# First batch alone through the layer norm, weight residue on VectorE, identity transposes on TensorE ahead of the first rows

**Trace summary.** The page is one execution under the profiler, slowest core; times in us unless marked ns, Lnnn a source line. Parts: engine busy times, 40 slices in busy tenths (PEclk is TensorE's granted clock), DMA queues, the critical chain, the costliest instruction groups (busy, mean ns, idle before and its releaser), DMA issues.

```text
span 889.3 us, 18807 instructions
## 1 busy us (share of the span) xinstructions
PE 851.5 (96%) x6660; PEld 712.1 (80%) x6660; DVE 593.0 (67%) x1627; ACT 478.8 (54%) x1568; POOL 357.4 (40%) x304
## 2 busy tenths in 40 slices
PE   4999999999999999899999999999999999999997
PEld 4889999999998888687666656677777768899997
DVE  6577777777774385632656776766677654488887
ACT  3665665656562022334887782666666565533332
POOL 2234333433430010003556595767776664620000
PEclk9999999999999999999999999999999999999999
DMA  4112011120224103410000000000200110000000
GB/s 139 34 34 67 32 56 41 32 65 32 69 108 154 71 1 128 180 36 1 1 1 2 1 2 1 1 1 1 95 1 7 42 49 1 1 2 13 13 12 12
DMA packets 12378, 34.20 MB, mean 38 GB/s; under 512 B 2810, under 2 KB 7866, under 8 KB 11298
## 3 DMA queue, kind: packets, MB, share of 16 engines
q1 hardware_dynamic: 12322, 33.47, 10.9%
HBM read 32.41 MB, written 1.05 MB: 38 GB/s over the span
## 4 chain that ended last, share of the span: by engine, by line
PE 78%; DVE 9%; ACT 4%; POOL 4%; issue 3%; DMA 1%; SPq 0%; DVEq 0%; POOLq 0%
PE bank L1950 15%; PE bank L2379 6%; PE bank L2492 6%; PE bank L2066 6%; PE bank L1962 5%; PE bank L2418 4%; PE bank L2450 3%; PE bank L2442 3%; PE bank L2573 3%; PE bank L2431 3%; PE bank L1973 3%; PE bank L2196 2%; PE bank L2003 2%; PE bank L1988 2%; PE bank L2338 2%
## 5 line engine op out<-in xcount | busy, mean ns | idle before, releaser
L714 POOL TENSOR_TENSOR norm<-norm,half 128x8 f32<-128x8 f32 x32 | 52.6, 1644 | 133.9 <-DVE norm L939 133.9
L1950 PE MATMUL bank<-W_hi,H_hi 128*128 128x384 f32 x256 | 94.5, 369 | 1.7 <-DVE H_lo L923 0.7
L810 POOL TENSOR_TENSOR work<-work,l_rc 128x512 f32<-128x512 f32 x64 | 65.4, 1045 | 61.7 <-DVE l_rc L1303 61.7
L1950 PE MATMUL bank<-W_lo,H_hi 128*128 128x384 f32 x256 | 86.8, 339 | 0.0
L1950 PE MATMUL bank<-W_hi,H_lo 128*128 128x384 f32 x256 | 86.6, 338 | 0.0
L1785 ACT ACTIVATE work<-bank,l_nm 128x256 f32<-128x256 f32 x128 | 59.0, 473 | 41.5 <-DVE l_nm L1297 41.1
L766 POOL TENSOR_TENSOR work<-work,a_rc 128x512 f32<-128x512 f32 x64 | 65.4, 1043 | 39.3 <-DVE a_rc L1233 39.1
L1527 ACT ACTIVATE sq_out<-work 128x128 f32<-128x128 f32 x128 | 38.6, 303 | 55.4 <-DVE work L988 53.1
L1297 DVE TENSOR_REDUCE l_nm<-bank 128x2 f32<-128x512 f32 x64 | 41.2, 686 | 38.2 <-PE bank L2431 38.2
L691 POOL TENSOR_TENSOR ln_r<-ln_var,half 128x2 f32<-128x2 f32 x24 | 16.8, 700 | 123.7 <-DVE ln_var L890 123.5
L1229 DVE TENSOR_REDUCE a_nm<-bank 128x2 f32<-128x512 f32 x64 | 42.9, 674 | 33.4 <-PE bank L2325 33.2
(11 more groups left out here) (277 smaller groups left out, 2556.6 us busy)
## 6 DMA issues: line engine op xcount, KB each, us to landing
HN<-in_w_head SPq DMA_DIRECT2D x14, 512.0 KB, 3.3
work<-in_qkv_b SPq DMA_DIRECT2D x16, 192.0 KB, 3.5
o_w<-in_o_w SPq DMA_DIRECT2D x1, 2048.0 KB, 10.6
big<-in_wq SPq DMA_DIRECT2D x1, 2048.0 KB, 11.8
o_w<-in_wo_T SPq DMA_DIRECT2D x1, 2048.0 KB, 16.9
big<-in_e_gu SPq DMA_DIRECT2D x1, 2048.0 KB, 7.4
work<-in_wkc SPq DMA_DIRECT2D x1, 1536.0 KB, 6.2
big<-in_qr_T SPq DMA_DIRECT2D x1, 1536.0 KB, 6.5
```

Of the source, the lines that this page charges most:

```text
L714: nc.gpsimd.tensor_tensor(norm[:, 1, a, :], norm[:, 0, a, :], half[:, 0:NT], ALU.pow).then_inc(ss_pow, 1)
L810: nc.gpsimd.tensor_tensor(l_p[:, n], l_p[:, n], l_rc[:, n, :].unsqueeze(2).broadcast_to([P, TB, S]), ALU.mult).then_inc(lp_ok, 1)
L1950: ins = mm(PJ[t % 3][:, 0:3 * D0], x_part[:, k, cols], w_part[:, j, k, 0:3 * D0], start=(k == 0 and m == 0), stop=(k == KT - 1 and m == 2))
```

**Timings so far.**

| what | value |
|---|---|
| median of 3 runs | 892.04 us (890.96 to 892.29) |
| the profiled execution's own time | 891.27 us |
| its span in the trace | 889.3 us |
| PE busy over the span | 851.5 us (96%) |
| DVE busy over the span | 593.0 us (67%) |
| PE in the chain that ended last | 78% |
| mean granted TensorE clock | 0.998 |
| granted clock in each stretch from 8 to 40 us | 1.00 |
| x of batch 0 in memory, first VectorE instruction | 3.58 us |
| identity load: issued, landing after | 1.25 us, 2.5 us |
| weights of head 0 rounded (ScalarE, 1.04 us) from | 7.37 us |

**Computes.**

```python
hs = _layernorm(x)
q = (hs @ q_w.T + q_b).reshape(B, L, 16, 128)      # k and v likewise
beta = softplus(hs @ b_w.T + b_b)
qn, kn = _l2norm(q / scale), _l2norm(k)
attn = einsum('bnhid,bnhjd->bnhij', qc, kc)        # in chunks of 64 rows
out = einsum('bnhij,bnhjd->bnhid', attn * mask, beta * v)
x = x + (out * silu(hs @ og_w.T)) @ o_w.T + o_b
```

**Modification.** In the first head, batch 0 goes through the layer norm before the statistics of batch 1. W_lo of head 0 is computed by VectorE instead of GpSimd. `input_lo(0)` comes before `ln_apply(0, 1)`, the statistics of batch 3 follow the first tile, and ScalarE copies batch 0 to HT before it rounds batch 1. On TensorE, 14 transposes of the identity into bank 7 stand before the transposes of batch 0 and 10 behind them; nobody reads them. Batch 1 is transposed after tile 0, and batch 2 after tile 2 instead of tile 1.

```diff
@@ gpsimd
             ln_power(0, 0)
             ln_power(0, 1)
-            weights_lo(0, 0, w_first)
             ln_power(0, 2)
             ln_power(0, 3)
@@ vector
             input_stats(0)
+            ln_apply(0, 0)
             input_stats(1)
-            ln_apply(0, 0)
+            v.wait_ge(w_hi, 1)
+            nc.vector.tensor_tensor(W_lo[:, 0].rearrange("p k c -> p (k c)"), w_first,
+                                    W_hi[:, 0].bitcast(F32).rearrange("p k c -> p (k c)"), ALU.subtract).then_inc(w_lo, 1)
+            input_lo(0)
             ln_apply(0, 1)
             input_stats(2)
-            input_lo(0)
             input_lo(1)
-            input_stats(3)
             ln_apply(0, 2)
@@ vector, head_rows
                 for t in range(NT):
                     take_tile(h, j, t, after, pairs)
+                    if not after and t == 0:
+                        input_stats(3)
                     if not after and t == 1:
@@ scalar
             input_hi(0)
+            input_columns(0)
             input_hi(1)
-            input_columns(0)
             input_columns(1)
@@ tensor
+            def turn_identity(count):
+
+                for n in range(count):
+                    nc.tensor.transpose(bank[7][:, n % 4 * P:n % 4 * P + P], ident[:, :], ident[:, :])
+
             pe.wait_ge(ld_c, 16)
+            turn_identity(14)
             ln_turn(0, 0, bank[6])
-            ln_turn(0, 1, bank[7])
+            turn_identity(10)
@@ tensor, head
                     project_tile(h, j, t, after)
-                    if not after and t == 1:
+                    if not after and t == 0:
+                        ln_turn(0, 1, bank[7])
+                    if not after and t == 2:
                         ln_turn(0, 2, bank[6])
```

**Estimate beforehand.** TensorE, close to always busy from 14 us on, was taken as the bound, with VectorE pacing the first head. 3.1 us gained at tile 6, less 0.3 in the second head, gave 892.04 - 2.8 = 889.2 us, range 887.6 to 890.8.

**After the run.** Run time stayed within half a per cent, down by 0.24%.

| | kernel before | kernel after |
|---|---|---|
| median | 891.70 us (889.64 to 892.94, 12 runs) | 889.27 us (887.40 to 891.81, 12 runs) |
| the profiled execution's own time | 891.27 us | 888.74 us |
| its span | 889.3 us | 886.8 us |
| mean granted TensorE clock of the profiled execution | 0.998 | 0.996 |

The ratio of the times is 0.9976 with a 95% interval of 0.9967 to 0.9985: faster by 2.1 us, between 1.3 and 2.9. The forecast was 889.2 us.

The account below looks back on a forecast made before the run.

Parts of the forecast that it names:

- The start: First head: HN of batch 0 near 7.1 us, W_lo 9.6, H_lo 10.4, first projection near 10.5 us, 3.2 us earlier.
- The collision: Ahead of HN of batch 1: VectorE's product, 2.20 us instead of about 0.19 while GpSimd makes W_lo, loses that collision.
- The pace: First matmuls: identity transposes bring 0.17 us instead of 0.32 forward, up to 1.8 us on twelve matmuls, most not reaching the end.
- The first head: Tile 3 starts near 15.8 us, tile 4 at 18.2, tile 6 at 24.1 against 27.28: 3.1 us gained at tile 6.
- The second head: VectorE's chain leads there for a moment, and 0.3 us of the gain is let go.
- Nothing later changes: Behind the second head, a busy TensorE carries the lead to the end: 892.04 - 2.8 = 889.2 us.
- The strongest way to end slower: First head: slow pace until 11.5 us, statistics of batch 3 hold tiles back; costs the 3 us and 1 more, 893.0 us.

**Why the prediction was right in its total, and where it missed.**

The kernel went from 891.70 to 889.27 us; 889.2 was forecast, as 2.8 us less than 892.04. The main cause is that the first projection of head 0 no longer waits for two batches: with batch 0 alone through the layer norm, and W_lo (the residue of the first weights) made by VectorE in 1.22 us, it starts at 10.63 us instead of 13.71, and a TensorE that is close to always busy carries that lead to the end. Without the identity transposes the changed kernel kept 2.4 us of its 3.6 us lead behind the first stage and took 890.51 us against 892.17. The old order with W_lo alone moved to VectorE wasn't run, so how the 3.1 us divide between the order and W_lo is known from one side only: with the new order and W_lo on GpSimd the first projection stood at 11.41 us, 2.3 us before the 13.71 of the old order, and W_lo on VectorE gave the last 0.8 to 1.0.

- **The start.** Forecast: normed rows of batch 0 near 7.1 us, W_lo near 9.6, H_lo near 10.4, first projection near 10.5. Measured: 6.9, 9.9, 10.5 and 10.63. Right.
- **The collision.** Forecast: a tiny operation of VectorE (two columns; the forecast said three) that took 2.20 us while GpSimd made W_lo goes back to about 0.19. It took 0.16. With W_lo back on GpSimd a VectorE operation of 0.15 us took 2.06, and the first projection and the stage behind the first started 1.0 us later: W_lo on VectorE is about 1 us of the 3.6. That isn't the collision alone, as the first projection there waited for W_lo, ready at 11.31 us instead of 9.88. The Trainium skill, "GPSIMD Engine Reference", section "Specifications", says that GpSimd shares its SBUF interfaces with VectorE and contends with VectorE instructions that have two SBUF inputs. The traces agree: both stalled operations, of 2.20 and 2.06 us, have two inputs in SBUF and each ends when the GpSimd operation does.
- **The pace.** Forecast: the transposes bring the quick pace forward, 0.17 us instead of 0.32 a matmul, at most 1.8 us, and most of it is lost because VectorE sets the pace. Measured: 1.3 us of lead with the identity transposes alone in the old order, and only 0.66 us waited away, so most of it came through. But their time of 891.24 us, ratio 0.9988 (0.9976 to 1.0001), can't be told from no gain, as in that trace the clock fell later on and took as much back. This term was mis-sized, and it isn't a constant: in one execution of the old order the pace turned quick at 16.3 us by itself, and counted from the first projection the transposes are worth 1.5 us against the execution in which it turned past 18 us, and 0.6 us against that one. The fourteen transposes ended at 6.9 us, where 7.5 was forecast.
- **The first head.** Forecast: tile 3 near 15.8, tile 4 at 18.2, tile 6 at 24.1 us by following VectorE's list. Measured: 15.60, 17.86, 23.79. Right, each a little early. (From 27.28 to 24.1 is 3.2 us; the forecast wrote 3.1.)
- **The second head.** Forecast: 0.3 us lost there. Measured: nothing; the lead was 3.5 us at tile 6 and 3.5 us at the scores of head 0.
- **"Nothing later changes."** This step missed. At 368 us the lead was 3.8 us; behind a 2.7 us gap in which TensorE waits for VectorE, eight matmuls took 3.42 us instead of 1.99, at a granted clock of 0.60 over 4 us, and 2.4 us were left to the end. With sixteen transposes of the identity in the gap the clock stayed at 1.00 and the changed kernel took 886.16 us, 3.1 us less; the two profiled executions differ by 1.4 us, and the rest comes with executions whose mean clock leaves no room for the later fall near 530 us either. It isn't a cost of the change alone: the same filling took the kernel before from 892.61 to 890.43 us.

So the total came out right by luck, because two wrong terms cancel: the forecast had 2.8 us of lead and no loss later, and the traced lead was 3.6 us with 1.2 us of it lost again, behind that gap. The gain itself was 2.4 us by the medians and 2.1 by the ratio, not 2.8; the kernel before measured 0.3 us less than the 892.04 us that the forecast started from, and that hid most of the difference. How much of the 3.6 us is there in every execution is less sure. With the gap filled in both kernels, their executions at a mean clock of 0.999 or more took 888.4 and 888.6 us in the old order and 886.0 to 886.3 us in the changed one, 2.1 to 2.7 us apart, though in different comparisons and on different chips. The strongest way to end slower, the slow pace standing until 11.5 us and the tiles held back by the statistics of batch 3, didn't happen: even with no identity transposes at all, and the slow pace until 15.3 us, the new order stayed 2.4 us ahead.

**What to carry to other kernels.**

At the start of a kernel send the smallest piece through the whole chain alone, and ask of each operation ahead of the first matmul whether that matmul needs it: two batches side by side put the first matmul about 2 us back here (13.71 us, against 11.41 us with batch 0 first and W_lo still on GpSimd), and only the first was needed. Keep a long GpSimd operation away from a VectorE chain of tiny ones, since one stalled operation of 0.16 us grew to 2.2. A difference of a few microseconds in a kernel that is bound by TensorE should be checked against its idle gaps: where the clock may fall behind a gap, the place where the lead was won and the time at the end tell different stories, and filling the gap with transposes that nobody reads is a cheap test and here gained about as much as the change itself, 2.2 us in the old order and 3.1 us in the new.

**What the runs showed of the hardware.**

- A wait of TensorE as short as 2.7 us can be followed by half the clock for some microseconds: 0.50 from 368 to 370 us in the changed kernel, while the kernel before had 1.00 behind a gap of the same 2.72 us. The Trainium skill, "TensorE: Matmul & The Clock Gate", section "What's actually happening", says that the lower clock is the default and activity releases it, and its section "Why this matters for your kernels" advises against idle gaps between bursts of matmuls. The fall behind the gap and the clock of 1.00 in all three traces with the gap filled agree with the first. The gap here is shorter than those that the second warns of, and the clock fell behind it all the same in three of five traces; in the other two the same gap cost nothing. Windows of the changed kernel without its identity transposes ahead of the first rows, where it was worst:

```profile
370.00:372.00 2.00, 2.00 (x7) 0.63 0.00 0
372.00:374.00 2.00, 2.00 (x10) 0.50 0.00 0
374.00:376.00 2.00, 2.00 (x6) 0.50 0.00 0
376.00:378.00 2.00, 2.00 (x10) 0.66 0.00 0
378.00:380.00 2.00, 2.00 (x15) 1.00 0.00 0
```

- At the start the granted clock in the records doesn't tell the level: the windows from 12 to 18 us of the kernel before read 1.00, while from 14.2 to 17.4 us matmuls of 384 columns were 0.32 us apart, which is the level of 1.2 GHz (384 / 0.32 us); at 19 us they were 0.17 us apart, close to that of 2.4 GHz. There only the distance between the starts could be read.
- In the changed kernel the first projection hangs on the landing of the first weights, since ScalarE casts them, VectorE takes W_lo and only then H_lo. The cast began at 7.58 us in its trace and at 8.42 in that of the same kernel with 26 transposes more near 288 us, and the first projection came at 10.63 and 11.47 us, just as far apart.
